# Rotary sines moved: ScalarE copies the projections to SBUF, GpSimd multiplies

## Chip, cores and metric

The kernel runs on the 8 cores of one Trainium2 chip. Each core computes two of the sixteen sequences and shares nothing with the others. The metric is the device time of the slowest core in microseconds.

## What is computed

Sixteen sequences of 256 tokens, 128 channels, all in float32. The input is layer-normalised; from it come two branches. One is a 16-head attention with latent keys and values (here "a"). The other (here "f") has two layers of windowed attention, each with 8 heads of 64, rotary positions, a layer norm and a gated MLP. Their product is added to the input, and a state-space block with a small mixture of experts (here "c") follows. The change touches the rotary part of branch f:

```python
def rotate_half(x):
    x1, x2 = jnp.split(x, 2, axis=-1)
    return jnp.concatenate([-x2, x1], axis=-1)
...
q = l2norm(q) * qs
k = l2norm(k) * ksc
...
q = q * cos * scale + rotate_half(q) * sin * scale
k = k * cos / scale + rotate_half(k) * sin / scale
```

## The kernel before

Channels lie on the 128 partitions, tokens along the free dimension. A core's two sequences are called halves, b = 0 and 1. In a layer l of branch f, step `f_proj(l, b, p)` handles two of the eight heads (pair p of 0 to 3): TensorE computes the queries and keys of the pair, 256 tokens each, into one PSUM bank of 512 columns. Four banks (`bank0` to `bank3`) go round in the order of use, for every step that needs one; a bank is taken again when its readers have signalled `work_read`.

Before, VectorE multiplies the bank by the cosine table into `QK` (L1248) and by the sine table into `sines` (L1249), and signals `turned`. ScalarE waits for `turned`, squares the bank into `squares` for the norms (L943) and gives the bank back. SP waits for `turned` and issues two DMAs that swap neighbouring partitions of `sines` into `swapped` (L1711). GpSimd waits for them, adds `swapped` to `QK` (L1627) and signals `rotated`. `sines` and `swapped` have two buffers a half (`NSIN` = 2), so the third unit waits for the first one's `rotated`. The norms are applied later: `f_norms` sums the squares on TensorE, ScalarE forms the inverse roots, and `k_final` (VectorE) scales the keys after `rotated`. `f_att(l, b, s)` then runs the windowed attention in seven steps: scores on TensorE (L493), masked minimum on VectorE (L1282), exponentials on ScalarE (L981), normalisation on GpSimd (L1653), transposes (L510), a copy on ScalarE (L992), and the product with the values. `f_wo`, `f_ln`, `f_mlp` follow; their shift copies into `hT` (VectorE) feed what comes next.

Branch a has steps of its own: `a_proj` and `a_kv` (projections into a PSUM tensor of four banks, `quad`, copied to `Q4` by ScalarE and to `K4` by VectorE), eight `a_max` (scores, and on VectorE two reductions, L1378), two `a_maxT` (the maxima transposed, copied by ScalarE and spread by four small DMAs, L1732), ten `a_exp` (scores again, exponentials on ScalarE, L1054, product with the values) and `a_out`. All `a_max` and `a_exp` use `quad` in turn.

The order is written out as a string, `MERGE` (L157): each letter takes the next step of half 0 or 1 of branch f, of branch a, of `c_weights` (c), or of 24 dummy products on TensorE (w, L413) that write to a bank and are never read. Every engine walks through the same list and does its own part of each step, strictly in order, held only by semaphores. The steps of block c follow in a list of their own. ScalarE loads a function table whenever a step needs another one than the last (logarithm and exponential, Gelu, Silu).

Of the kernel before, what the change touches and what calls it, by code (L numbers as in the profile page):

```python
# [67 lines left out]
def layout():  # L68
# [47 lines left out]
).split()  # L116

F_NAMES = (
    "ln_rstd shifted squared turned rotated "
    "k_rnorm k_final norms q_rnorm f_v f_v2 f_negmax f_exp f_rsum f_probs f_probsT f_oT "  # L120
    "f_affine x1 c_rstd c_xn f_gelu f_hidden f_res f_silu f_gated "
).split()
# [12 lines left out]
for r in range(PLANES):  # L135
# [19 lines left out]

NWARM = 24
MERGE = (  # L157
    "ww00waww1100a110a1a11a001www10w0ww1ww10ww0a10aw110a1aww011a01a010a11a01w10a10a101a001aw1001ww10a1a00"
    "aw0010a1010a10a10a01010ac010101w"
)  # L160


# [14 lines left out]
def build(nc, x, w, tables, out):  # L177
    place, spans, width = layout()
    ctx = ExitStack()
    with ctx:  # L180
# [689 lines left out]
        def _(act):  # L870
# [64 lines left out]
            def f_proj(l, b, p):  # L935

                log_exp()
                k = l * FP + p

                act.wait_ge(*bank_filled(("f_qk", l, b, p)))  # L940
                t, free = bank_to_read(("f_qk", l, b, p))
                act.wait_ge(S["turned", b], k + 1)
                A(squares[:, b, p, :, :].rearrange("p i t -> p (i t)"), t[:, :], ACT.Square)\  # L943
                    .then_inc(S["squared", b], 1)
                act.wait_ge(S["squared", b], k + 1)
                act.sem_inc(free, 1)  # L946
# [236 lines left out]
        def _(dve):  # L1183
# [54 lines left out]
            def f_proj(l, b, p):  # L1238
                k = l * FP + p
                if p == 1 and l == 0 and b == 0:  # L1240
                    rotary(1)
                    dve.wait_ge(setup, SETUP)
                if k >= NSIN:

                    dve.wait_ge(S["rotated", b], k - NSIN + 1)
                dve.wait_ge(*bank_filled(("f_qk", l, b, p)))
                t, _ = bank_to_read(("f_qk", l, b, p))
                TT(QK[:, p, :, tokens(b)], rows2(t[:, :]), rope[:, l, 0:4:2, :], ALU.mult)  # L1248
                TT(sines[:, b, k % NSIN, :, :], rows2(t[:, :]), rope[:, l, 1:4:2, :], ALU.mult)\  # L1249
                    .then_inc(S["turned", b], 1)  # L1250
            def f_norms(l, b, part):

# [360 lines left out]
        @block.gpsimd  # L1613
        def _(gp):
            for n, (dst, value) in enumerate((
                    (EPS, 1e-5), (HALF_SHIFT, LN_SHIFT / 2), (HALF_SHIFT8, LN_SHIFT / 2 + LN_8),
                    (ONE, 1.0), (UNUSED, 0.0),
                    (hT[:, :, 0:1], 0.0), (VA[:, :, :], 1.0),
                    (cxp[:, :, 0:TAPS - 1], 0.0))):
                gp.memset(dst, value).then_inc(consts, 1)  # L1620
            assert n + 1 == CONSTS

            def f_proj(l, b, p):

                k = l * FP + p
                gp.wait_ge(S["swapped", b, k % NSIN], 32 * (k // NSIN + 1))
                gp.tensor_tensor(QK[:, p, :, tokens(b)], QK[:, p, :, tokens(b)], swapped[:, b, k % NSIN, :, :], ALU.add)\  # L1627
                    .then_inc(S["rotated", b], 1)

            def c_weights():  # L1630

                gp.wait_ge(weights("inp"), 16)
                for i, j in enumerate(range(XCONV, XBC)):
                    rows = W[:, place["inp"][0] + DI + j * 128:place["inp"][0] + DI + j * 128 + 128]
                    gp.tensor_tensor(conv_w[:, i, :, :], conv_w[:, i, :, :],
                                     rows.unsqueeze(1).to_broadcast([128, TAPS, 128]), ALU.mult)\
                        .then_inc(S["conv_weights"], 1)

            def c_weight(n):

                if weights_by(n) == "weights_pool":
                    bb, h = n // MH, n % MH
                    gp.wait_ge(S["cb_prod"], bb + 1)
                    gp.wait_ge(S["decay"], n + 1)
                    gp.tensor_tensor(dec[bb][:, h, :], dec[bb][:, h, :], cbp[:, bb, :], ALU.mult)\
                        .then_inc(S["weights_pool"], 1)

            def f_att(l, b, s):

                if 1 <= s < FP + 1:  # L1650
                    P = pair(MS, b, s - 1).rearrange("p (r k) -> p r k", r=4)
                    gp.wait_ge(S["f_rsum", b], l * FP + s)
                    gp.tensor_tensor(P, P, pair_rows(frs, b, s - 1).unsqueeze(2).to_broadcast([128, 4, 128]), ALU.mult)\  # L1653
                        .then_inc(S["f_probs", b], 1)

            def c_diag(k):

                if k == 0:
                    return
                gp.wait_ge(S["dA"], 1)  # L1660
                bb, h = 2 * k // MH, 2 * k % MH
                blocks = [128, 2, 2, 128]
                gp.tensor_tensor(diag[:, k], ident.unsqueeze(1).unsqueeze(1).to_broadcast(blocks),  # L1663
                                 dt_dA[:, 2 * bb:2 * bb + 2, h:h + 2].rearrange("p i h -> p h i").unsqueeze(3)
                                 .to_broadcast(blocks), ALU.mult).then_inc(S["diag_pool"], 1)

            def c_mix(e):

                gp.wait_ge(S["gates"], NB)
                gp.wait_ge(S["expert"], e + 1)  # L1670
                a, share = rows2(eg[e])[:, 1, :], gt[:, 1, e:e + 1].to_broadcast([128, SEQ])
                if e == 0:
                    gp.tensor_tensor(mix[:, 1, :], a, share, ALU.mult).then_inc(S["mixed_pool"], 1)
                    return
                gp.tensor_tensor(a, a, share, ALU.mult).then_inc(S["shared"], 1)
                gp.wait_ge(S["shared"], e)
                gp.wait_ge(S["mixed_pool"], e)
                gp.tensor_tensor(mix[:, 1, :], a, mix[:, 1, :], ALU.add).then_inc(S["mixed_pool"], 1)

            steps = {  # L1680
                "f_proj": f_proj, "f_att": f_att, "c_weights": c_weights, "c_weight": c_weight, "c_mix": c_mix,
                "c_diag": c_diag,
            }

            run(steps)

        @block.sync
        def _(sp):
            def load(i):

                a, e = spans[i]
                sp.dma_start(W[:, a:e], w[:, a:e]).then_inc(weights_in[i], 16)

            sp.dma_start(x_rows[:, :, :], x).then_inc(S["x_loaded"], 16)
            load(0)
            load(1)
            sp.dma_start(rope0, tables).then_inc(tables_in, 16)
            for i in range(2, 5):
                load(i)

            def f_proj(l, b, p):

                k = l * FP + p
                sp.wait_ge(S["turned", b], k + 1)
                if k >= NSIN:
                    sp.wait_ge(S["rotated", b], k - NSIN + 1)
                row = NB * NSIN * 2 * SEQ
                every_other = [[2 * row, 64], [1, 2 * SEQ]]
                for i in range(2):
                    to, of = swapped[i:, b, k % NSIN, :, :], sines[1 - i:, b, k % NSIN, :, :]  # L1710
                    sp.dma_start(bass.AP(to.tensor, to.offset, every_other),  # L1711
                                 bass.AP(of.tensor, of.offset, every_other)).then_inc(S["swapped", b, k % NSIN], 16)

            def f_v(l, b):

                for j in range(2):
                    sp.wait_ge(S["f_v", b], l * 2 + j + 1)

                    to, of = (slice(0, 64), slice(64, 128))[::1 - 2 * j]
                    sp.dma_start(V2[to, b, :], V[of, 2 * b + j, :]).then_inc(S["f_v2", b], 16)  # L1720

            def f_norms(l, b, part):

                if l == 0 and part == 0 and b == 1:
                    for i in range(5, len(spans)):
                        load(i)

            def a_maxT(b):

                sp.wait_ge(S["m_rows"], b + 1)  # L1730
                for g in range(HG):
                    sp.dma_start(Q4[32 * g + ADH:32 * g + ADH + 1, :, tokens(b)], mx[HG * g:HG * g + HG, b, :])\  # L1732
                        .then_inc(S["m_spread", b], 16)

            def c_end(b):

                sp.wait_ge(S["out_rows"], b + 1)
                sp.dma_start(out[:, 2 * b:2 * b + 2, :], out_rows[:, 2 * b:2 * b + 2, :]).then_inc(S["out_stored"], 16)

            steps = {  # L1740
                "f_proj": f_proj, "f_norms": f_norms, "f_v": f_v, "a_maxT": a_maxT, "c_end": c_end,
            }

            run(steps)
            sp.wait_ge(S["out_stored"], 16 * NB)
# [143 lines left out]
```

## Time and profile before

| what | value |
|---|---|
| time, three runs | 215.0, 234.3, 239.87 us (median 234.3) |
| the profiled execution's own time | 215.03 us |
| its span (first to last instruction), slowest core | 213.2 us |
| spans of the eight cores | 210.6 to 213.2 us |
| mean granted TensorE clock of the cores | 0.971 to 0.992 |
| busy: VectorE, ScalarE, GpSimd | 144.5, 126.3, 60.6 us |

Times in views of the trace are counted from the start of the span of core 7. PE is TensorE's matmul, DVE is VectorE, ACT is ScalarE, POOL is GpSimd, SP issues the DMAs. An arrow in a row names what ended the idle time ahead of an instruction. The 1.8 us between span and time lie around the program.

### The profile page before, as it was taken

Reading aid. Unit: us, or ns where it says so; the run is one execution under the profiler, and the core shown is the slowest. Engines: PE = TensorE matmul, PEld = TensorE weight load, DVE = VectorE, ACT = ScalarE, POOL = GpSimd, SP = SyncE. Lnnn points to the kernel's source line nnn. Section 1 sums busy time; section 2 is a strip of 40 time slices with the busy share of each in tenths; the row PEclk is TensorE's granted clock in tenths of the full one; section 3 lists DMA queues with packets and bytes.
Section 4 is the critical chain, followed back from the end, with each engine's and each line's share of the span. In section 5 each row is a group of like instructions: output and inputs, shape, how many; then the busy total and the mean of one; then the engine's idle time right before and its main releaser. Section 6 shows DMA issues by size and latency. Waiting matters only on the chain.

```text
span 213.2 us, 4135 instructions; the slowest of 8 cores (210.6 to 213.2 us)
## 1 busy us (share of the span) xinstructions
PE 190.7 (89%) x1392; PEld 120.2 (56%) x1392; DVE 144.5 (68%) x406; ACT 126.3 (59%) x292; POOL 60.6 (28%) x70
## 2 busy tenths in 40 slices
PE   6989999977999999999897996999996999998832
PEld 2675555655776757756545653766773544453421
DVE  2694988875757589879745566236566279899972
ACT  3246643798521965665697769641885384832681
POOL 2029240143310000442263103340000004577920
PEclk9999999999999999999999999799998899999995
DMA  5944289930000002023212000000000000000001
GB/s 122 308 180 185 78 188 317 331 82 0 3 3 5 0 0 76 26 103 105 89 58 51 0 3 0 3 2 3 0 2 0 0 0 0 0 5 0 0 2 49
DMA packets 5156, 12.66 MB, mean 59 GB/s; under 512 B 880, under 2 KB 1424, under 8 KB 4880
## 3 DMA queue, kind: packets, MB, share of 16 engines
q1 hardware_dynamic: 5136, 12.41, 18.9%
q8 instruction: 11, 0.18, 0.4%
q14 instruction: 9, 0.07, 0.1%
HBM read 6.87 MB, written 0.26 MB: 33 GB/s over the span
## 4 chain that ended last, share of the span: by engine, by line
PE 65%; DVE 20%; issue 7%; ACT 4%; POOL 2%; DVEq 0%; ACTq 0%; POOLq 0%
PE bank L493 5%; PE quad L394 4%; PE bank L413 4%; PE bank L478 4%; PE bank L672 3%; PE bank L771 3%; PE bank L510 3%; PE quad L635 3%; PE quad L657 3%; DVE MS L1282 3%; PE bank L435 3%; PE bank L580 3%; PE bank L553 3%; PE bank L525 3%; PE bank L436 2%
## 5 line engine op out<-in xcount | busy, mean ns | idle before, releaser
L1627 POOL TENSOR_TENSOR QK<-QK,swapped 128x512 f32<-128x512 f32 x16 | 20.2, 1271 | 57.6 <-DMA swapped<-sines 57.6
L1653 POOL TENSOR_TENSOR MS<-MS,frs 128x512 f32<-128x512 f32 x16 | 16.6, 1039 | 42.6 <-DVE frs L1292 42.6
L981 ACT ACTIVATE MS<-MS,fnm 128x128 f32<-128x128 f32 x64 | 24.8, 388 | 5.1 <-DVE fnm L1282 3.8
L1282 DVE CUSTOM_DVE_ANT_0 MS<-bank,W,qn 128x128 f32<-128x128 f32 x64 | 18.3, 347 | 8.4 <-PE bank L493 8.0
L1378 DVE TENSOR_REDUCE nmax<-quad 128x4 f32<-128x1024 f32 x16 | 18.8, 1220 | 1.6 <-PE quad L635 1.3
L943 ACT ACTIVATE squares<-bank 128x512 f32<-128x512 f32 x16 | 9.6, 597 | 15.9 <-DVE sines L1249 15.7
L1054 ACT ACTIVATE PT<-quad 128x1024 f32<-128x1024 f32 x16 | 15.5, 1018 | 3.1 <-PE quad L657 2.5
L510 PE MATMUL bank<-W,MS 128*128 128x128 f32 x64 | 11.2, 300 | 5.7 <-POOL MS L1653 5.7
L413 PE MATMUL bank<-W 128*128 128x256 f32 x48 | 13.4, 395 | 1.5 <-ACTq L946 0.7
L992 ACT ACTIVATE PP<-bank 128x512 f32<-128x512 f32 x16 | 9.5, 595 | 8.4 <-PE bank L510 8.4
L1248 DVE TENSOR_TENSOR QK<-bank,rope 128x512 f32<-128x512 f32 x16 | 11.0, 687 | 5.0 <-PE bank L436 4.3
L1663 POOL TENSOR_TENSOR QK<-W,dt 128x512 f32<-128x512 f32 x3 | 3.1, 1048 | 37.7 <-ACT dt L1101 37.7
L493 PE MATMUL bank<-QK 64*64 64x128 f32 (+1 forms) x192 | 13.4, 304 | 0.0
L510 PEld LDWEIGHTS bank<-W,MS 128*128 128x128 f32 x64 | 7.3, 147 | 8.7 <-POOL MS L1653 7.2
L981 ACT ACTIVATION_READ_ACCUMULATOR MS<-MS,fnm 128x1 f32 x64 | 11.9, 186 | 0.0
L493 PEld LDWEIGHTS bank<-QK 64*64 64x64 f32 (+1 forms) x192 | 8.1, 149 | 6.0 <-issue 4.0
L1296 DVE COPY squares<-bank 128x256 f32<-128x256 f32 x16 | 6.7, 420 | 6.9 <-PE bank L529 6.6
L580 PE MATMUL bank<-hn,W 128*114 128x256 f32 (+1 forms) x48 | 11.2, 383 | 0.0
L879 ACT ACT_TABLE_LOAD x8 | 10.3, 1283 | 1.4 <-POOL hT L1620 1.1
L1249 DVE TENSOR_TENSOR sines<-bank,rope 128x512 f32<-128x512 f32 x16 | 10.9, 680 | 0.0
L413 PEld LDWEIGHTS bank<-W 128*128 128x128 f32 x48 | 8.2, 189 | 4.5 <-issue 3.8
L886 ACT ACT_TABLE_LOAD x8 | 10.3, 1283 | 0.5 <-ACT K L1121 0.2
(219 smaller groups left out, 428.5 us busy)
## 6 DMA issues: line engine op xcount, KB each, us to landing
swapped<-sines SPq DMA_DIRECT2D x32, 128.0 KB, 2.1
W<-w SPq DMA_DIRECT2D x1, 1562.0 KB, 17.5
W<-w SPq DMA_DIRECT2D x1, 1561.5 KB, 11.8
V<-V SPq DMA_DIRECT2D x8, 128.0 KB, 6.3
W<-w SPq DMA_DIRECT2D x1, 793.5 KB, 6.8
W<-w SPq DMA_DIRECT2D x1, 642.5 KB, 9.8
W<-w SPq DMA_DIRECT2D x1, 544.0 KB, 8.5
W<-w SPq DMA_DIRECT2D x2, 256.0 KB, 6.4
```

Source lines behind the costliest of these rows:

```text
L413: mm(t[:, 0:SEQ], wt("fqk0_0")[:, 0:128], wt("fqk0_0"), start=True, stop=True)
L493: m = mm(t[rows, j * SW:j * SW + SW][:, into], QK[lo:lo + 64, 2 * g + j, 0, tokens(b)][:, q], QK[lo:lo + 64, 2 * g + j, 1, tokens(b)][:, k ...
L510: m = pe.transpose(t[:, i * 128:i * 128 + 128], pair(MS, b, s)[:, i * 128:i * 128 + 128], ident)
L580: m = mm(t[0:HCN[c], half * SEQ:half * SEQ + SEQ], wt(f"w1{l}")[:, a:a + HCN[c]], hn[:, tokens(b)], start=True, stop=True)
L981: m = A(P, P, ACT.Exp, scale=-1.0, bias=pair_rows(fnm, b, s)[:, i:i + 1], accum_out=pair_rows(fsum, b, s)[:, i:i + 1])
L1054: A(PT[:, s % 2, 2 * i:2 * i + 2, :, :].rearrange("p n c q -> p (n c q)"), quad[:, i * 1024:i * 1024 + 1024], ACT.Exp, scale=ADH ** -0.5). ...
L1248: TT(QK[:, p, :, tokens(b)], rows2(t[:, :]), rope[:, l, 0:4:2, :], ALU.mult)
L1249: TT(sines[:, b, k % NSIN, :, :], rows2(t[:, :]), rope[:, l, 1:4:2, :], ALU.mult)\
L1282: dve.tensor_tensor_reduce(pair(MS, b, s)[:, c], t[:, a:a + 128], wt("band")[:, i % 2 * 128:i % 2 * 128 + 128], qn[:, 2 * b + i % 2, h:h + ...
L1378: dve.tensor_reduce(out[:, 2 * i:2 * i + 2, :], quad[:, i * 1024:i * 1024 + 1024].rearrange("p (g t k) -> p g t k", g=2, t=2), AXX, ALU.ma ...
L1627: gp.tensor_tensor(QK[:, p, :, tokens(b)], QK[:, p, :, tokens(b)], swapped[:, b, k % NSIN, :, :], ALU.add)\
L1653: gp.tensor_tensor(P, P, pair_rows(frs, b, s - 1).unsqueeze(2).to_broadcast([128, 4, 128]), ALU.mult)\
```

## The change

ScalarE copies the projections from the bank into `sines` as they are, and signals `copied`; only then does it wait for `turned` and square the bank. VectorE waits for `copied` and does the cosine product alone. GpSimd multiplies `sines` in place by the sine table and signals `sined`, on which SP's swap DMAs now wait. GpSimd's sum of a unit is issued one unit later, behind the next unit's product (the last one in `f_norms`), and waits for `turned` too. The wait for a free buffer moves from VectorE to ScalarE. The order string is another one, with the same steps: it starts with half 1's projections, moves steps of branch a and dummies to other places, and ends with `c_weights`.

```diff
--- before.py
+++ after.py
@@ -116,7 +116,7 @@
 ).split()
 
 F_NAMES = (
-    "ln_rstd shifted squared turned rotated "
+    "ln_rstd shifted squared turned copied sined rotated "
     "k_rnorm k_final norms q_rnorm f_v f_v2 f_negmax f_exp f_rsum f_probs f_probsT f_oT "
     "f_affine x1 c_rstd c_xn f_gelu f_hidden f_res f_silu f_gated "
 ).split()
@@ -155,8 +155,8 @@
 
 NWARM = 24
 MERGE = (
-    "ww00waww1100a110a1a11a001www10w0ww1ww10ww0a10aw110a1aww011a01a010a11a01w10a10a101a001aw1001ww10a1a00"
-    "aw0010a1010a10a10a01010ac010101w"
+    "a110ww0w1wa0wwwa1a0w1a101a00w1w1a0wa0aw0a01w1010101a010a101a010a010a1ww1aa10ww1w0aw11a01a1101ww101a1"
+    "010w1000a00a1010a01000a1w1001w1c"
 )
 
 
@@ -938,7 +938,10 @@
                 k = l * FP + p
 
                 act.wait_ge(*bank_filled(("f_qk", l, b, p)))
+                if k >= NSIN:
+                    act.wait_ge(S["rotated", b], k - NSIN + 1)
                 t, free = bank_to_read(("f_qk", l, b, p))
+                A(sines[:, b, k % NSIN, :, :], rows2(t[:, :]), ACT.Identity).then_inc(S["copied", b], 1)
                 act.wait_ge(S["turned", b], k + 1)
                 A(squares[:, b, p, :, :].rearrange("p i t -> p (i t)"), t[:, :], ACT.Square)\
                     .then_inc(S["squared", b], 1)
@@ -1240,13 +1243,9 @@
                 if p == 1 and l == 0 and b == 0:
                     rotary(1)
                     dve.wait_ge(setup, SETUP)
-                if k >= NSIN:
-
-                    dve.wait_ge(S["rotated", b], k - NSIN + 1)
-                dve.wait_ge(*bank_filled(("f_qk", l, b, p)))
+                dve.wait_ge(S["copied", b], k + 1)
                 t, _ = bank_to_read(("f_qk", l, b, p))
-                TT(QK[:, p, :, tokens(b)], rows2(t[:, :]), rope[:, l, 0:4:2, :], ALU.mult)
-                TT(sines[:, b, k % NSIN, :, :], rows2(t[:, :]), rope[:, l, 1:4:2, :], ALU.mult)\
+                TT(QK[:, p, :, tokens(b)], rows2(t[:, :]), rope[:, l, 0:4:2, :], ALU.mult)\
                     .then_inc(S["turned", b], 1)
             def f_norms(l, b, part):
 
@@ -1623,9 +1622,25 @@
             def f_proj(l, b, p):
 
                 k = l * FP + p
+                gp.wait_ge(setup, SETUP if l > 0 else 2)
+                gp.wait_ge(S["copied", b], k + 1)
+                gp.tensor_tensor(sines[:, b, k % NSIN, :, :], sines[:, b, k % NSIN, :, :], rope[:, l, 1:4:2, :], ALU.mult)\
+                    .then_inc(S["sined", b], 1)
+                if p > 0:
+                    add_swapped(l, b, p - 1)
+
+            def add_swapped(l, b, p):
+
+                k = l * FP + p
                 gp.wait_ge(S["swapped", b, k % NSIN], 32 * (k // NSIN + 1))
+                gp.wait_ge(S["turned", b], k + 1)
                 gp.tensor_tensor(QK[:, p, :, tokens(b)], QK[:, p, :, tokens(b)], swapped[:, b, k % NSIN, :, :], ALU.add)\
                     .then_inc(S["rotated", b], 1)
+
+            def f_norms(l, b, part):
+
+                if part == 0:
+                    add_swapped(l, b, FP - 1)
 
             def c_weights():
 
@@ -1678,7 +1693,7 @@
                 gp.tensor_tensor(mix[:, 1, :], a, mix[:, 1, :], ALU.add).then_inc(S["mixed_pool"], 1)
 
             steps = {
-                "f_proj": f_proj, "f_att": f_att, "c_weights": c_weights, "c_weight": c_weight, "c_mix": c_mix,
+                "f_proj": f_proj, "f_norms": f_norms, "f_att": f_att, "c_weights": c_weights, "c_weight": c_weight, "c_mix": c_mix,
                 "c_diag": c_diag,
             }
 
@@ -1701,7 +1716,7 @@
             def f_proj(l, b, p):
 
                 k = l * FP + p
-                sp.wait_ge(S["turned", b], k + 1)
+                sp.wait_ge(S["sined", b], k + 1)
                 if k >= NSIN:
                     sp.wait_ge(S["rotated", b], k - NSIN + 1)
                 row = NB * NSIN * 2 * SEQ
```

The order strings begin as follows, step by step (a step's numbers are layer, half, part; branch a's count its groups).

```
before: first_x w w f_proj.0.0.0 f_proj.0.0.1 w keep_x w w f_proj.0.1.0 f_proj.0.1.1 f_proj.0.0.2 f_proj.0.0.3
        a_proj f_proj.0.1.2 f_proj.0.1.3 f_norms.0.0.0 a_kv f_norms.0.1.0 a_max.0 f_v.0.1 f_norms.0.1.1 a_max.1
after:  first_x keep_x f_proj.0.1.0 f_proj.0.1.1 f_proj.0.0.0 w w f_proj.0.0.1 w f_proj.0.1.2 w a_proj f_proj.0.0.2
        w w w a_kv f_proj.0.1.3 a_max.0 f_proj.0.0.3 w f_norms.0.1.0 a_max.1 f_v.0.1 f_norms.0.0.0 f_norms.0.1.1
```

Two later parts of the new string, the attention of layer 0 and the projections of layer 1:

```
f_att.0.1.0 w f_att.0.1.1 a_max.3 f_att.0.0.0 w a_maxT.0 f_att.0.0.1 a_max.4 w f_att.0.0.2 a_exp.0 f_att.0.0.3
f_att.0.1.2 w f_att.0.1.3 f_att.0.0.4 f_att.0.1.4 f_att.0.0.5 f_att.0.1.5 f_att.0.0.6 f_att.0.1.6 a_max.5 f_wo.0.0
...
f_proj.1.0.0 f_mlp.0.1.1 f_proj.1.0.1 a_max.7 f_proj.1.1.0 w w f_proj.1.1.1 a_exp.3 a_maxT.1 f_proj.1.1.2 f_proj.1.0.2
w w f_proj.1.1.3 w f_proj.1.0.3 a_exp.4 w f_norms.1.1.0 f_v.1.1 a_exp.5 f_norms.1.0.0 f_norms.1.1.1 a_exp.6 f_att.1.1.0
```

## Rows read from the trace of the kernel before

**Rows 1.** Page, first part: busy us (share of the span) and instructions of each engine.

```profile
PE 190.7 (89%) x1392; PEld 120.2 (56%) x1392; DVE 144.5 (68%) x406; ACT 126.3 (59%) x292; POOL 60.6 (28%) x70
```

**Rows 2.** Busy time by stretch: start:end, length, each engine's busy us (instructions), clock, DMA.

```profile
11.00:40.00 29.00, 28.39 (x189) 17.28 (x188) 23.21 (x45) 14.87 (x33) 10.08 (x8) 1.00 0.65 200
40.00:80.00 40.00, 36.48 (x373) 25.94 (x365) 27.56 (x96) 25.89 (x82) 8.27 (x8) 1.00 0.12 35
80.00:160.00 80.00, 74.52 (x669) 49.71 (x668) 50.09 (x158) 53.45 (x129) 20.85 (x18) 0.98 0.11 35
```

**Rows 3.** Groups by line: names, shapes, count, busy us, mean ns, idle before and releaser.

```profile
L1627 POOL TENSOR_TENSOR QK<-QK,swapped 128x512 f32<-128x512 f32 x16 | 20.2, 1271 | 57.6 <-DMA swapped<-sines 57.6
...
L1653 POOL TENSOR_TENSOR MS<-MS,frs 128x512 f32<-128x512 f32 x16 | 16.6, 1039 | 42.6 <-DVE frs L1292 42.6
...
L413 PE MATMUL bank<-W 128*128 128x256 f32 x48 | 13.4, 395 | 1.5 <-ACTq L946 0.7 <-DVEq L1289 0.4 <-DVEq L1337 0.4
...
L1248 DVE TENSOR_TENSOR QK<-bank,rope 128x512 f32<-128x512 f32 x16 | 11.0, 687 | 5.0 <-PE bank L436 4.3 <-POOL QK L1627 0.4 <-DVE hid L1334 0.2
...
L1249 DVE TENSOR_TENSOR sines<-bank,rope 128x512 f32<-128x512 f32 x16 | 10.9, 680 | 0.0
...
L992 ACT ACTIVATE PP<-bank 128x512 f32<-128x512 f32 x16 | 9.5, 595 | 8.4 <-PE bank L510 8.4
```

**Rows 4.** Chain that ended last: start us, length, what; first and last sine.

```profile
8.37 0.58 PE bank L435 x2
...
8.94 0.43 PE bank L436 x2
...
10.63 0.68 DVE sines L1249
...
105.14 0.61 DVE sines L1249
```

**Rows 5.** Timeline, first burst: start us, length, engine, line, operation.

```profile
8.15 0.60 ACT L916 ACTIVATE xn<-bank 128x512 f32<-128x512 f32 x1
...
12.14 0.69 DVE L1248 TENSOR_TENSOR QK<-bank,rope 128x512 f32<-128x512 f32 x1
...
12.75 0.68 DVE L1249 TENSOR_TENSOR sines<-bank,rope 128x512 f32<-128x512 f32 x1
...
13.35 0.68 DVE L1248 TENSOR_TENSOR QK<-bank,rope 128x512 f32<-128x512 f32 x1
...
13.53 0.60 ACT L943 ACTIVATE squares<-bank 128x512 f32<-128x512 f32 x1 [1.52 <-DVE sines L1249]
...
14.19 1.27 POOL L1627 TENSOR_TENSOR QK<-QK,swapped 128x512 f32<-128x512 f32 x1 [12.56 <-DMA swapped<-sines]
...
20.18 2.42 ACT L1032 ACTIVATE Q<-quad,W 128x512 f32<-128x512 f32 x4
...
24.81 2.48 DVE L1363 COPY K<-quad 128x512 f32<-128x512 f32 x4 [0.18 <-PE quad L609]
```

**Rows 6.** Timeline, layer 0: the issues of the four DMAs of a_maxT.

```profile
62.73 2.61 SPq L1732 DMA_DIRECT2D Q<-mx  x4
```

**Rows 7.** DMA view: issues, count, KB each, median us to landing.

```profile
swapped<-sines SPq DMA_DIRECT2D x32, 128.0 KB, 2.1
...
out<-hid SPq DMA_DIRECT2D x2, 128.0 KB, 1.7
```

**Rows 8.** Timeline, end of the string: a table load, c_weights on VectorE, TensorE's wait.

```profile
158.75 1.28 ACT L886 ACT_TABLE_LOAD   x1
...
159.97 0.48 DVE L1196 TENSOR_SCALAR W<-W 128x128 f32<-128x128 f32 x2
...
161.89 1.36 PE L724 MATMUL bank<-x1T,W 128*128 128x256 f32 x4 [1.73 <-DVE x1T L1357]
```

**Rows 9.** Timeline, last layer: products of two SBUF operands on GpSimd and VectorE.

```profile
189.00 1.95 POOL L1645 TENSOR_TENSOR QK<-QK,PT 128x384 f32<-128x384 f32 x2
...
190.00 1.37 DVE L1545 TENSOR_TENSOR QK<-QK,PT 128x384 f32<-128x384 f32 x1 [0.22 <-DVE K L1520]
```

## The prediction

> **What bounds the kernel now.** The busy times of the page [rows 1] show TensorE at 89% of the span, VectorE at 68%, ScalarE at 59%, GpSimd at 28%. The busy time by stretch [rows 2] shows where the missing 11% of TensorE lies: from 11 to 160 us, which the steps of the order string fill but for its start, it idles 0.62 up to 40 us (the first projections), 3.52 up to 80 (layer 0's attention and MLP) and 5.49 up to 160 (layer 1), together 9.63 us. The stretch from 160 on is work that the change leaves alone. TensorE takes its steps in one written order, so relief of another engine can only come out of these 9.63 us. The 24 dummy products (L413, 48 records [rows 3]) fill gaps as well, but both strings have 24 of them: they move and don't vanish. Last the chain that ended last [rows 4]: VectorE's sine product is on it in five pieces, 0.68 first and 0.61 last, 3.20 us together. That is what taking the sines off VectorE is worth where nothing comes in their place.
>
> **The projections.** VectorE loses 16 sine products of 0.680 (10.9 us), ScalarE gains 16 copies PSUM to SBUF of 128x512 (L992 is that shape: 0.595, so 9.5 us), GpSimd gains 16 products in SBUF [rows 3]. No row shows that product; the nearest are the sum L1627 at 1.271 (two whole operands of 128x512) and L1653 at 1.039 (one operand broadcast). I take 1.27, as both operands are whole, and 1.04 as the other end. Busy time alone would hide all this: ScalarE and GpSimd have room.
>
> The order within a unit decides. Before, VectorE's pairs follow each other at 12.14 and 13.35, 1.2 us a unit, while ScalarE squares the unit before; a square starts 0.10 after the sine (12.75 + 0.68, then 13.53) [rows 5]. Now ScalarE copies, VectorE waits for the copy, and ScalarE's square waits for VectorE's cosine before the next unit's copy may begin on the same in-order queue: 0.60 + 0.10 + 0.69 + 0.10 + 0.60 = 2.09 us a unit, against two pairs of passes, 0.86, on TensorE [rows 4]. A bank stays taken about as long as before, but units no longer overlap. Behind a waiting square stand on ScalarE the next copy and whatever the string puts there; behind that VectorE's next cosine and reduction, and TensorE for banks.
>
> **The first burst, by hand.** (A unit is named layer.half.pair, as 0.1.2.) The first projection starts as before, near 8.3 [rows 4]: x's transposes take the place of two dummies. ScalarE is free at 8.75 [rows 5] plus 0.6 for the kept x, 9.35. Its squares of 0.1.0, 0.1.1, 0.0.0, 0.0.1 and 0.1.2 then end at 11.4, 13.5, 15.6, 17.7 and 19.8. The latents' copy (0.6 like any such) and the four Q4 copies (2.42 [rows 5]) follow to 22.8, the copy of 0.0.2 to 23.4, its cosine to 24.2. TensorE reaches a_kv at 20.9, is let through by the Q4 copies one by one and loses 0.6. VectorE's K4 copies (2.48 [rows 5]) are queued behind the cosine of 0.0.2, so they run 24.2 to 26.75. TensorE has done 0.1.3 at 25.2 and waits for the last K4 copy in a_max.0 until 26.85: 1.65. Together 2.25 instead of 0.62: **+1.6**.
>
> GpSimd in this burst: a product and a sum are 2.54 us a unit, slower than ScalarE's 2.09, and between the end of a sine and its sum lie 2.9 us (10.63 + 0.68 = 11.31 to 14.19 [rows 4, 5]: two DMA issues and the landing, behind the one unit that the sum is held back). Its last sum ends near 35 by this count; the scores of 0.1.0 come after 40. Covered. The 32 swap DMAs stay; on SP they now wait for GpSimd's sine, and a_maxT's DMAs stand behind them in the same queue, which my times for a_exp take along.
>
> **Layer 0, attention to MLP.** The new string has a_max.3, a_max.4, a_maxT.0 and a_exp.0 among the attention steps, where dummies stood. VectorE's reductions for a_max.3 (45.0 to 47.4) stand before its minima of half 0, so ScalarE's exponentials of 0.0 begin at 47.8 and a_maxT.0's copy behind them ends near 49.8. Its four DMAs are issued 0.6 apart (2.61 for four [rows 6]) and land about 1.7 to 2.1 later (other DMAs of up to 128 KB [rows 7]), at 53.5; TensorE is at a_exp.0 at 51.9 and waits 1.6. It waits 1.6 again before the transposes of 0.1.3 (VectorE's scores of 0.1.2 just in front, then GpSimd's normalisation) and 1.2 around a_exp.1 and the layer norms, where the shift of hT sits behind a_max.5's reductions. That is 4.4, against 3.52: **+0.9**. In it: two w1 steps side by side need one table switch and back, two loads of 1.28 fewer [rows 8], hidden now behind w1's own matmuls.
>
> **Layer 1.** Carried on the same way, the waits are 0.8 (1.1.0's cosine is behind a_max.7's reductions until 95.8, so 1.1.1's square ends at 99.3 and only then gives 1.1.2 a bank, for which TensorE comes at 98.6), 1.1 (a_maxT.1's copy ends at 101.7, its DMAs at 105.4, TensorE is at a_exp.4 at 104.3), 1.0 (transposes in half 1), 2.2 (the same in half 0, which runs alone at the end) and 0.9 (last layer norm): 6.0 against 5.5 [rows 2]: **+0.5**. GpSimd's sum of 1.0.1 ends 0.4 us before ScalarE's copy of 1.0.3 needs the buffer: covered, narrowly.
>
> **The end of the string.** c_weights stood between the last MLP and f_end; VectorE's products there and ScalarE's table load lie in front of x1, while TensorE idles 1.73 [rows 8]. At the end of the string they are hidden behind TensorE's three 512-wide dummy products. But log_exp is now loaded before the second half's square, which takes back most: **-0.4**.
>
> **A rule against it.** VectorE's product of two SBUF operands of 128x384 took 1.37 us, begun at 190.00 while GpSimd held two such until 190.95; a whole 128x512 one from PSUM takes 0.687 [rows 3, 9]. The Trainium skill ("SBUF — State Buffer", section "SBUF: two separate sides") says that VectorE with two SBUF inputs and GpSimd take one port pair in turns, each for a whole instruction; the row agrees. By it GpSimd's 20 us more could hold up the few VectorE operations that read SBUF alone, and the sum would be 221 (the third rival); with none of them meeting it stays 217.6. The cosine reads PSUM and one SBUF operand, so I count nothing for it.
>
> **Sum.** 1.6 + 0.9 + 0.5 - 0.4 = +2.6 us on the profiled execution's 215.0: **217.6 us** (+1.2%). The median of the runs shown, 234.3, is of executions that spread from 215.0 to 239.9, far wider than anything worked out here; I forecast against the profiled one. Bounds: with GpSimd's product at 1.04 nothing above changes; each hand count of a wait may be off by a half, some 4 us over about ten waits, so 213 to 222.
>
> **Rivals.**
> - *Faster: the new string fits.* Dummies lie where I find waits (six in layer 1's projections instead of one), and VectorE gets its 0.6 us a unit back. For it: the 3.20 us on the chain. Then the sines leave the chain (-3.2) and the end of the string gives most of its 1.73 [rows 8], 1.5: 215.0 - 4.7 = 210.3. Against it: the 2.09 us a unit, which no order of steps shortens. Chance 0.22.
> - *Slower: GpSimd becomes late.* Its queue waits for a swap's DMA with the next sine behind it; where two units of one half follow each other, the next sine covers 1.27 of the 2.9 and 1.65 us are idle. Place: layer 1, between 1.1.0 and 1.0.3, with 0.4 us to spare. It decides once a sum is more than 0.4 late; from there each of the last four units costs ScalarE's copy, and so TensorE's bank, about 1.65: 217.6 + 6.6 = 224. Against it: GpSimd idles 57.6 us before its sums [rows 3]. Chance 0.2.
> - *Port.* VectorE's layer-norm product, rope and hT shifts wait for a GpSimd product each time they meet, up to 1.27: three meetings, 217.6 + 3.8 = 221. Against it: the layer norms of layer 0 run while GpSimd has nothing. Chance 0.08.
>
> **How the numbers follow.** Forecast 0.5, rivals 0.22, 0.2 and 0.08. About 2%, 4.3 us, is what a measurement of this kernel tells from no change. Faster by more than that (under 210.7): most of the first rival, 0.2. Slower (over 219.3): the second, half of the third, and the upper quarter of the forecast, 0.33. Within: 0.47. The range that leaves out no more than 2 in 10 runs from 209 to 225; the forecast's own is 213 to 222.
>
> **What would show it.** VectorE's busy time falls to about 133.6 us, ScalarE's becomes 126.3 + 9.5 - 3 x 1.28 = 132, GpSimd's 81. In the first burst copy, cosine and square must repeat every 2.1 us; if squares come at 1.2, my serial unit is wrong. TensorE should idle before a_max.0 with a K4 copy as releaser, and before a_exp.0 and a_exp.4 for DMAs. If its idle time from 11 to 160 is below 9 us, the first rival holds; if ScalarE's copies wait for GpSimd's sums, the second; if VectorE's two-operand products lengthen, the third.

## The result and the profile after

The changed kernel is slower: 238.29 us median of 4 runs (237.36 to 239.91) beside 224.68 (215.00 to 239.87) for the kernel before, a ratio of 1.105 [1.095, 1.114]. The ratio compares only the runs that count as fast for their kernel (215.0 and 215.05 us before, 236.8 to 238.4 after), so it is larger than that of the medians. A second set on another chip gave 237.85 beside 214.99, 1.103 [1.099, 1.108]. The forecast was 217.6, and 225 the top of its range.

The spans of the profiled execution's cores, with the granted clock, show that two things happened:

```profile
core 0: 235.6 us, clock 0.851
core 1: 234.6 us, clock 0.853
core 2: 220.5 us, clock 0.981
core 3: 221.8 us, clock 0.965
core 4: 234.3 us, clock 0.860
core 5: 234.8 us, clock 0.854
core 6: 222.3 us, clock 0.966
core 7: 220.9 us, clock 0.974
```

Pairs of cores (0 and 1, 4 and 5) stand at a clock near 0.85 and need 14 us more than the others, and the slowest core sets the time. In every execution of this work a core is either at 0.871 and below ("fallen") or at 0.935 and above ("at full clock"), the two cores of a pair always together, so the two effects can be told apart. (At full clock means without the fall; these cores too have short stretches at the 1.2 GHz level: core 7 is at 0.50 from 50 to 52 us.)

- **At full clock** the changed kernel's cores take 220.5 us (median of 14), those of the kernel before 211.6 (all runs beside the experiments): +8.9.
- **Fallen pairs** need 234.8 us. In the kernel before 24 of 244 pairs had fallen, in the changed one 13 of 20 and, on the other chip, 12 of 24, with at least one pair in each of its 11 executions. So 14 us come on top in every run. A fallen pair of the kernel before takes 232.3 us (median of 48 cores), 21 more than one at full clock: where a pair has fallen in both, the two kernels are only 2.5 us apart.

Core 0, by stretches of 2 us (columns as in [rows 2]; the third from the end is the granted clock), shows where it falls:

```profile
8.00:10.00 2.00, 1.91 (x9) 1.73 (x10) 0.79 (x2) 1.74 (x3) 0.00 (x0) 1.00 1.00 320
10.00:12.00 2.00, 2.00 (x11) 1.77 (x10) 0.78 (x2) 1.05 (x3) 1.27 (x1) 1.00 0.79 292
12.00:14.00 2.00, 2.00 (x10) 1.71 (x10) 0.69 (x1) 1.13 (x3) 1.26 (x1) 0.93 0.48 185
14.00:16.00 2.00, 2.00 (x6) 1.01 (x5) 1.74 (x3) 1.12 (x3) 1.63 (x2) 0.81 0.35 131
```

TensorE has been busy without a gap from the first projection on; within 12 to 14 us its clock goes from the 2.4 GHz level to 0.81 of it. It is back at 1.00 from 180 to 200 us. Cores 3 and 7 of the same execution are as busy (2.00 of 2.00 in each of these stretches) and stay at 1.00, so unbroken work alone does not decide it.

Now a core at full clock. Core 7 by the stretches of [rows 2]:

```profile
11.00:40.00 29.00, 26.44 (x161) 15.94 (x159) 18.27 (x23) 15.51 (x29) 19.27 (x16) 1.00 0.44 139
40.00:80.00 40.00, 35.34 (x382) 23.56 (x380) 27.11 (x101) 24.68 (x86) 8.32 (x8) 0.96 0.27 81
80.00:160.00 80.00, 71.65 (x646) 47.33 (x643) 43.64 (x146) 51.67 (x128) 30.73 (x26) 0.98 0.11 35
```

TensorE idles 2.56, 4.66 and 8.35 us, together 15.57 instead of the 9.61 of [rows 2] (9.63 in the prediction's sum). Its waits in these stretches, by line, releaser, us in total, times and longest:

```profile
PE bank L510 <- POOL MS L1668: 5.8, 5, 2.2
PE quad L609 <- ACT Q L1035: 1.4, 1, 1.4
PE bank L646 <- DVE nmax L1377: 1.4, 1, 1.4
PE quad L635 <- DVE K L1362: 1.1, 1, 1.1
PE bank L493 <- DVEq L1288: 1.0, 1, 1.0
PE quad L657 <- DMA Q<-mx: 0.9, 1, 0.9
PE bank L563 <- DVE hT L1192: 0.8, 1, 0.8
PE bank L553 <- DVE squares L1295: 0.7, 1, 0.7
...
```

L609 is a_kv, L635 the scores of a_max.0, L646 a_maxT's transposes, L657 a_exp, L493 the local scores, L510 their transposes, L553 w_o, L563 the layer norm. The groups that answer to [rows 3], on the same core:

```profile
L1248 DVE TENSOR_TENSOR QK<-bank,rope 128x512 f32<-128x512 f32 x16 | 11.0, 690 | 18.6 <-ACT sines L944 18.4
...
L944 ACT ACTIVATE sines<-bank 128x512 f32<-128x512 f32 x16 | 9.6, 600 | 3.1 <-PE bank L436 1.6 <-ACT squares L946 0.9 <-ACT mx L1044 0.2
L946 ACT ACTIVATE squares<-bank 128x512 f32<-128x512 f32 x16 | 9.6, 598 | 15.7 <-DVE QK L1248 15.7
...
L1627 POOL TENSOR_TENSOR sines<-sines,rope 128x512 f32<-128x512 f32 x16 | 20.6, 1292 | 38.1 <-ACT sines L944 38.1
L1637 POOL TENSOR_TENSOR QK<-QK,swapped 128x512 f32<-128x512 f32 x16 | 20.2, 1270 | 3.9 <-DMA swapped<-sines 3.9
```

VectorE's cosines idle 18.6 us ahead of ScalarE's copies, ScalarE's squares 15.7 ahead of the cosines: the two engines take turns. GpSimd's sums hardly wait for transfers any more (3.9 instead of 57.6).

### The profile page after: what moved, and what is told of

Its sections match the earlier page's. It is cut to its first block, busy times and chain, and to the rows that moved or that the text cites. A ratio compares the mean times of both kernels' runs of the same rounds, so it can differ in the third digit from the quotient of the medians.

```text
span 235.6 us, 4162 instructions; the slowest of 8 cores (220.5 to 235.6 us)
## 1 busy us (share of the span) xinstructions
PE 213.9 (91%) x1392; PEld 132.4 (56%) x1392; DVE 137.1 (58%) x390; ACT 131.9 (56%) x305; POOL 80.7 (34%) x86
## 4 chain that ended last, share of the span: by engine, by line
PE 63%; DVE 16%; ACT 6%; issue 6%; DMA 4%; POOL 1%; SPq 1%; DVEq 0%; ACTq 0%
PE bank L580 5%; PE bank L493 5%; PE quad L657 4%; PE bank L672 4%; PE bank L553 4%; DVE MS L1281 4%; PE bank L510 4%; PE quad L635 3%; DMA MS<-tables 3%; PE bank L478 3%; PE bank L771 3%; PE bank L588 3%; PE bank L525 3%; PE bank L435 2%; PE bank L468 2%
## 5 line engine op out<-in xcount | busy, mean ns | idle before, releaser
L1627 POOL TENSOR_TENSOR sines<-sines,rope 128x512 f32<-128x512 f32 x16 | 20.6, 1291 | 43.5 <-ACT sines L944 35.0
L510 PE MATMUL bank<-W,MS 128*128 128x128 f32 x64 | 12.6, 331 | 4.4 <-POOL MS L1668 4.4
L413 PE MATMUL bank<-W 128*128 128x256 f32 x48 | 15.9, 439 | 0.0
L493 PE MATMUL bank<-QK 64*64 64x128 f32 (+1 forms) x192 | 15.3, 338 | 0.6 <-DVEq L1288 0.6
L493 PEld LDWEIGHTS bank<-QK 64*64 64x64 f32 (+1 forms) x192 | 9.2, 167 | 7.5 <-issue 5.1
L944 ACT ACTIVATE sines<-bank 128x512 f32<-128x512 f32 x16 | 9.6, 599 | 6.0 <-PE bank L436 3.9
L510 PEld LDWEIGHTS bank<-W,MS 128*128 128x128 f32 x64 | 8.2, 161 | 7.7 <-POOL MS L1668 6.1
L580 PE MATMUL bank<-hn,W 128*114 128x256 f32 (+1 forms) x48 | 12.2, 417 | 0.0
L657 PE MATMUL quad<-Q,K 32*128 32x256 f32 x128 | 11.2, 458 | 1.0 <-DMA Q<-mx 1.0
L635 PE MATMUL quad<-K,Q 32*128 32x256 f32 x128 | 11.2, 458 | 0.5 <-DVE K L1362 0.5
```

Of the source, the lines that this page charges most:

```text
L413: mm(t[:, 0:SEQ], wt("fqk0_0")[:, 0:128], wt("fqk0_0"), start=True, stop=True)
L493: m = mm(t[rows, j * SW:j * SW + SW][:, into], QK[lo:lo + 64, 2 * g + j, 0, tokens(b)][:, q], QK[lo:lo + 64, 2 * g + j, 1, tokens(b)][:, k ...
L510: m = pe.transpose(t[:, i * 128:i * 128 + 128], pair(MS, b, s)[:, i * 128:i * 128 + 128], ident)
L580: m = mm(t[0:HCN[c], half * SEQ:half * SEQ + SEQ], wt(f"w1{l}")[:, a:a + HCN[c]], hn[:, tokens(b)], start=True, stop=True)
L635: m = mm(quad[:, g * 512 + qt * SEQ:g * 512 + qt * SEQ + SEQ], Q4[32 * g:32 * g + 32, a, q0:q0 + 128], K4[32 * g:32 * g + 32, a, bb * SEQ: ...
L657: m = mm(quad[:, g * 512 + c * SEQ:g * 512 + c * SEQ + SEQ], K4[32 * g:32 * g + 32, a, k0:k0 + 128], Q4[32 * g:32 * g + 32, a, bb * SEQ:bb ...
```

## Experiments

Two measures are given for each kernel: the median span of its cores at full clock (before: 211.6) and the fallen pairs among all. The rate of fallen pairs differs between chips, so that of the kernel before beside it is given: chip A 11 of 92, B 1 of 28, C none of 28, D 6 of 28, E 6 of 68. Ten of chip A's executions are a run of the kernel before, unaltered (control), to see whether pairs fall without the change: 5 of its 40 did.

**The two halves of the change, chip A.** Engines stands here for the code of ScalarE, VectorE, GpSimd and SP, order for the string. The changed engines in the order of before, and the old engines in the new order:

```diff
 # engines_only: after.py with the order string of before
-    "a110ww0w1wa0wwwa1a0w1a101a00w1w1a0wa0aw0a01w1010101a010a101a010a010a1ww1aa10ww1w0aw11a01a1101ww101a1"
-    "010w1000a00a1010a01000a1w1001w1c"
+    "ww00waww1100a110a1a11a001www10w0ww1ww10ww0a10aw110a1aww011a01a010a11a01w10a10a101a001aw1001ww10a1a00"
+    "aw0010a1010a10a10a01010ac010101w"
 # order_only: before.py with the same lines exchanged the other way
```

> The changed engine code with the old order string. Theory S (the serial unit: ScalarE copies, waits for VectorE's cosine, squares, 2.1 us a unit): the old string puts projections closer together, so full-clock cores take 221 us or more. Theory O (the new order string is the cost, the engine code is hidden): 211 to 214.

> The engine code of before with the new order string. Theory O: full-clock cores take about what the changed kernel's do, 219 to 222 us. Theory S: the string was not the cost; with overlapping units of 1.2 us it takes 211 to 215.

engines_only: 229.2 us (+17.6), 1 of 16 fallen. order_only: 218.4 (+6.8), 2 of 16. So the new engines alone are far worse, the new order alone is a loss too, and the new order wins back 8.7 of what the engines cost. TensorE's largest waits in order_only (core 2, 11 to 160 us) are, to 0.3 us, those of the changed kernel's core 2, but for a_kv (1.4) and a_max.0 (1.1):

```profile
PE bank L510 <- POOL MS L1653: 4.9, 3, 2.2
PE quad L657 <- DMA Q<-mx: 2.3, 2, 1.4
PE bank L646 <- DVE nmax L1378: 1.4, 1, 1.4
PE bank L493 <- DVEq L1289: 1.3, 2, 1.0
PE bank L563 <- DVE hT L1189: 1.1, 2, 0.8
PE bank L553 <- DVE squares L1296: 0.7, 1, 0.7
...
```

The waits in the two layers therefore come with the order, those in the first burst (1.4 + 1.1) with the engines.

**The closed chain.** ScalarE squares straight after its copy; VectorE's cosine waits for the square and frees the bank:

```diff
 # ScalarE, f_proj
-                act.wait_ge(S["turned", b], k + 1)
                 A(squares[:, b, p, :, :].rearrange("p i t -> p (i t)"), t[:, :], ACT.Square)\
                     .then_inc(S["squared", b], 1)
-                act.wait_ge(S["squared", b], k + 1)
-                act.sem_inc(free, 1)
 # VectorE, f_proj
-                dve.wait_ge(S["copied", b], k + 1)
+                dve.wait_ge(S["squared", b], k + 1)
...
                     .then_inc(S["turned", b], 1)
+                dve.wait_ge(S["turned", b], k + 1)
+                dve.sem_inc(free, 1)
```

> The changed kernel, but ScalarE squares the bank right after its copy, and VectorE's cosine comes last and gives the bank back: ScalarE no longer waits for VectorE in a unit. Theory S: units repeat every 1.2 to 1.3 us and full-clock cores come down from 221 to 212 to 216 us. Theory O: no more than 2 us are gained, 219 to 221.

> The changed engines in the order of before, with one difference: ScalarE takes the square straight after its copy, VectorE's cosine product comes last and frees the bank, so the three reads of a bank by two engines are no longer a closed chain of 2.09 us for each unit (ScalarE 1.2 us, VectorE 0.69 us can overlap between units). Compare with engines_only (229.2 us on cores at full clock). If the closed chain is what the old order can't bear, full-clock cores come back to 212 to 218 us. If the order alone is what is wrong (GpSimd's later sines and sums, late transfers), they stay at 226 to 230.

square_first (chip A): all 16 pairs fell, 234.4 us, so it said nothing of the chain at full clock. square_first_old_order (chip B) has the string of before as well: 226.5 instead of 229.2, none of 16 fallen. The chain costs 2.7 us there, not 11 to 17.

**Start, dummies, GpSimd's product, chip B.** One begins the order with the first 18 letters of before (the other steps follow as in the new order), one leaves out the first seven dummies, one GpSimd's product, so that its output is no longer right:

```diff
 # after_old_head
-    "a110ww0w1wa0wwwa1a0w1a101a00w1w1a0wa0aw0a01w1010101a010a101a010a010a1ww1aa10ww1w0aw11a01a1101ww101a1"
+    "ww00waww1100a110a1wwawa11a00w1w1a0wa0aw0a01w1010101a010a101a010a010a1ww1aa10ww1w0aw11a01a1101ww101a1"
 # no_first_dummies, TensorE, warm_step
                 t, free = next_bank()
+                if i < 7:
+                    return
 # no_sine_product, GpSimd, f_proj
-                gp.tensor_tensor(sines[:, b, k % NSIN, :, :], sines[:, b, k % NSIN, :, :], rope[:, l, 1:4:2, :], ALU.mult)\
-                    .then_inc(S["sined", b], 1)
+                gp.sem_inc(S["sined", b], 1)
```

> The changed kernel, whose order begins with the first 18 entries of the order of before (two dummies ahead of the first projection, half 0 first); the rest keeps the new order. About low clock: in the changed kernel 13 of 20 pairs of cores fell to a granted clock of 0.81, in engines_only 1 of 16. If the way in which TensorE's first 10 us are filled brings the fall, at most 4 of 16 pairs fall here; if ScalarE's and GpSimd's part in the burst brings it, about 10 of 16 fall again. On cores at full clock: 219 to 223 if the order's start is worth nothing, 224 to 229 if the old start is what cost engines_only its time.

> The changed kernel without its first seven dummy products (about 3 us of TensorE that nothing reads), so TensorE waits in the first burst for ScalarE to free banks instead of running dummies. If unbroken work of TensorE from 7.9 us on brings the fall to 0.81, at most 4 of 16 pairs fall; if the other engines bring it, 9 or more of 16 fall. Full-clock cores: 218 to 222, unless windows at clock 0.5 follow the waits, then 222 to 226.

> The changed kernel with GpSimd's product with the sines left out (the copies are moved as they are, 16 operations of 1.27 us gone; the output is wrong for that). GpSimd then touches the operands 1.3 us less per unit and the transfers start 1.4 us earlier. If GpSimd's hold on memory ahead of VectorE matters (rope tables 2.30 us instead of 0.88), VectorE's sum goes from 137 to under 135. If GpSimd's lateness matters, full-clock cores fall from 220.5 to 214 to 217; if the closed chain of copy, cosine and square is all, they stay at 219 to 221. Low clock: if GpSimd's part in the burst brings the fall, at most 4 of 16 pairs; otherwise 9 or more.

after_old_head: 229.0 us, 1 of 16 fallen. The old start alone undoes all that the new order had won back, and the fall with it. no_first_dummies: 220.8, 4 of 24 fallen. no_sine_product: 220.4, 8 of 24 fallen. GpSimd's 20 us of work, gone, change the full-clock time by 0.1; 8 of 24 lies between the two shares named beforehand, so whether the product has a part in the fall stays open. Its hold on memory is real all the same: the four operations that build the rope tables (L1228, smallest, median and largest ns), the second pair of which meets GpSimd's products, in the changed kernel (core 7) and without the product (core 0):

```profile
L1228 DVE TENSOR_SCALAR rope<-MS,W x4: 482/690/1485, 8.8 to 15.5; 128x512 f32<-128x512 f32 x4
```

```profile
L1228 DVE TENSOR_SCALAR rope<-MS,W x4: 477/482/487, 9.1 to 16.0; 128x512 f32<-128x512 f32 x4
```

**The fall again, and the fourth corner, chip C.** after_again is the changed kernel unaltered. order_extra_copies gives order_only a busier ScalarE in layer 0; after_new_head has the first 18 letters of the new order and the rest of the old; square_first_no_dummies joins two edits above.

```diff
 # order_extra_copies: order_only, ScalarE, f_proj
                 t, free = bank_to_read(("f_qk", l, b, p))
+                if l == 0:
+                    A(squares[:, b, p, :, :].rearrange("p i t -> p (i t)"), xn[:, :], ACT.Identity)\
+                        .then_inc(S["copied", b], 1)
+                    act.wait_ge(S["copied", b], k + 1)
                 act.wait_ge(S["turned", b], k + 1)
 # after_new_head
+    "a110ww0w1wa0wwwa1a00111a001w10w0ww1ww10ww0a10aw110a1aww011a01a010a11a01w10a10a101a001aw1001ww10a1a00"
+    "aw0010a1010a10a10a01010ac010101w"
```

> The changed kernel once more, unaltered, beside the next three on one chip. If the fall to a granted clock of 0.81 belongs to this kernel, at least 7 of 16 pairs of cores fall again and full-clock cores stand at 219 to 222 us; if it belonged to the chip or the hour, no more pairs fall than in the kernel before (1 in 10).

> The old engines in the new order (order_only, 218.4 us at full clock, 2 of 16 pairs fallen), and for each of layer 0's eight units one copy more by ScalarE, 128x512 from SBUF to SBUF, whose result the square then overwrites. If TensorE's unbroken start brings the fall only together with a busier ScalarE, at least 6 of 16 pairs fall here; if it needs GpSimd's product, or VectorE relieved, at most 3. Full-clock cores: 218 to 221.

> The changed kernel's engines; the first 18 entries of the order are the new ones, the rest is that of before. The fourth corner beside engines_only (old start, old rest: 229.2 us at full clock), after_old_head (old start, new rest: 229.0) and the changed kernel (new, new: 220.5). If the start alone is worth those 8.5 us, full-clock cores come to 219 to 222. If the new rest costs what order_only showed (4 us more idle in the two layers' attention), they come to 215 to 218. If only the whole new order suits the new engines, 226 or more. Low clock: with the new start 7 or more of 16 pairs if the start is the trigger.

> The changed engines and order, with ScalarE's square straight after its copy (chain opened) and without the first seven dummies. Square_first itself fell to low clock on every core, so its time at full clock is unknown. If the closed chain costs the 2.6 us of idle that it adds in the front, full-clock cores come to 217 to 218.5; if not, 220 to 221. Low clock: with gaps in TensorE's first 10 us at most 4 of 16 pairs, unless a busier ScalarE is enough, then 10 or more.

after_again: 220.6 us, 12 of 24 fallen, where none of 28 fell in the kernel before. order_extra_copies: 218.2, 19 of 24. after_new_head: 229.1, 10 of 16: the new start brings the fall without the rest, but no time; only start and rest together do (220.5). square_first_no_dummies: 219.7, 5 of 20. Opening the chain is worth 1.1 here (220.8 without dummies alone), between the 2.6 and the nothing that were expected.

**The waits ahead of a_exp, chip D.** a_exp.0 goes four places later, a_exp.4 three; the same with the old engines; and all three mends together.

```diff
 # after_exp_later; order_exp_later is order_only, mended is square_first_no_dummies with this string
-    "a110ww0w1wa0wwwa1a0w1a101a00w1w1a0wa0aw0a01w1010101a010a101a010a010a1ww1aa10ww1w0aw11a01a1101ww101a1"
+    "a110ww0w1wa0wwwa1a0w1a101a00w1w1a0wa0aw001w1a010101a010a101a010a010a1ww1aa10ww1w0w11a0a1a1101ww101a1"
```

> The changed kernel with two entries of the order moved back: a_exp.0 four places later (behind three attention entries and a dummy), a_exp.4 three places later. In the changed kernel TensorE waits 1.4 us for nmax and 1.4 us for the transfer mx to Q ahead of a_exp.0, and 1.0 us for the transfer ahead of a_exp.4. If these waits are cost, they vanish and full-clock cores come from 220.5 to 217 to 218.3. If they only stand where something else is late, the time is lost a few entries later and cores stay at 220 to 221.

> The same two moves in order_only (old engines, new order, 218.4 us at full clock). If the waits are cost, 215 to 216.3; if they only show it, 218 to 219.

> The change with all three mended: ScalarE squares straight after its copy, the first seven dummies are gone, a_exp.0 and a_exp.4 stand later. Full-clock cores: 216 to 217.5 if the gains add (220.5, less 1 as in square_first_no_dummies, less 2.5 to 3.5 for the waits), 219 to 220 if they don't. Pairs at low clock: about 1 in 4, as without the dummies. Not under 212: the kernel before stays faster in every theory.

227.5 us with 11 of 24 fallen, 223.1 with 11 of 20, 224.5 with 12 of 24: all three slower than the string that they mend. In order_exp_later (core 2, 11 to 180 us) the waits for the transfer are gone, but the transposes wait 6.6 instead of 4.9 and the norms 1.0 for squares:

```profile
PE bank L510 <- POOL MS L1653: 6.6, 4, 2.5
PE bank L646 <- DVE nmax L1378: 1.4, 1, 1.4
...
PE bank L446 <- ACT squares L943: 1.0, 1, 1.0
...
```

So taking these waits away gains nothing; none of the three had been expected to lose. Part of the loss is clock: core 2 of order_exp_later is at 0.50, the 1.2 GHz level, from 56 to 64 us, where core 2 of order_only is at 1.00, and its cores 3 and 4, which have another such stretch near 110 us, take 227.0 us instead of 221.5. In after_exp_later TensorE (core 7) waits 3.2 us before layer 1's norms for ScalarE's square, a wait that the changed kernel, with a_exp.4 in front of these norms, does not have. order_exp_later's fallen pairs were against the theory so far, that the fall needs a busier ScalarE.

**What brings the fall, chip E.** Three kernels with the old engines: order_only again; order_extra_copies without the first seven dummies; the kernel before with the same eight copies.

```diff
 # before_extra_copies: before.py, ScalarE, f_proj (order_again: order_only unaltered;
 # extra_no_dummies: order_extra_copies with the cut of no_first_dummies)
+                if l == 0:
+                    A(squares[:, b, p, :, :].rearrange("p i t -> p (i t)"), xn[:, :], ACT.Identity)\
+                        .then_inc(S["copied", b], 1)
+                    act.wait_ge(S["copied", b], k + 1)
```

> order_only once more: old engines, new order. If the fall needs the new start and a busier ScalarE together, at most 1 pair in 4 falls, near the rate of the kernel before in these runs; if the new start alone brings it and order_only's 2 of 16 was a quiet chip, half the pairs or more. Full-clock cores again 217 to 220.

> order_extra_copies (19 of 24 pairs fell) without the first seven dummies: ScalarE's eight additional copies stay, TensorE gets gaps in its first 16 us. If the unbroken start is needed, at most 1 pair in 4 falls; if the busier ScalarE is enough, 3 in 4 again.

> The kernel before with the same eight additional copies by ScalarE in layer 0 and nothing else. If the fall needs the new start, no more pairs fall than in the kernel before beside it; if a busier ScalarE is enough with any order, half or more. Full-clock cores 211 to 213, as the copies lie beside other work.

order_again: 218.4 us, 15 of 28 fallen, time 1.102 [1.096, 1.109] of the kernel before: the new order does it with the old engines too, and as the fall comes at 12 to 16 us, it is the order's start. The 2 of 16 before was on another chip. extra_no_dummies: 216.7, 5 of 24. before_extra_copies: 211.9, 1 of 48, time 1.000 [0.997, 1.003]. A busier ScalarE alone brings nothing; whether it makes the fall likelier with the new start (19 of 24 on chip C, all 16 in square_first on A) is not settled, as the chips differ. From 12 to 14 us, order_again's fallen core 0 and the same core of before_extra_copies, which has a gap there:

```profile
12.00:14.00 2.00, 2.00 (x11) 1.60 (x10) 2.00 (x5) 0.81 (x3) 0.00 (x0) 1.00 0.51 193
14.00:16.00 2.00, 2.00 (x6) 0.99 (x5) 1.97 (x5) 0.54 (x1) 1.73 (x2) 0.83 0.57 212
```

```profile
12.00:14.00 2.00, 1.54 (x8) 1.02 (x7) 2.00 (x4) 1.11 (x3) 0.11 (x1) 1.00 0.43 165
14.00:16.00 2.00, 1.97 (x8) 1.43 (x8) 2.00 (x4) 1.78 (x3) 1.36 (x2) 1.00 0.53 197
```

Over all kernels: with the new start 117 of 212 pairs fell; with the new start less its first seven dummies 26 of 92 (12 of them in mended, on chip D); with the start of before and some edit 3 of 96. On chip D leaving out the seven dummies did not help: 12 of 24 pairs fell in mended, 11 of 24 in after_exp_later. No kernel of these beats the one before; before_extra_copies equals it.

## Why the prediction was wrong

**The first burst held in sum.** The serial unit of 2.09 us showed: copies begin at 9.19, 11.33 and 13.40, squares at 10.62, 12.69 and 14.76. TensorE idles 2.56 us up to 40 where 2.25 was forecast, 1.4 in a_kv and 1.1 in a_max.0 where 0.6 and 1.65 were. The end of the string held too: TensorE waits 1.3 there (L729, for ScalarE's squares) instead of 1.73, the forecast -0.4. ScalarE's and GpSimd's busy times came out as forecast, 131.6 and 80.8 us; VectorE's is 136.8 instead of 133.6.

**Layer 0's sum held, its parts did not.** 4.66 us against 4.4. The transposes wait 2.5 instead of 1.6, and a_maxT.0's wait of 1.4 for VectorE's reduction (L646) was not in the working. Core 7 shows no wait for the spread transfers in layer 0; core 2, which stays at clock 1.00 there, waits 1.4 for them where 1.6 was forecast, 1.7 for transposes, and idles 5.18.

**Layer 1 is the term of the sum that was mis-sized:** 8.35 us against 6.0, so +2.9 where +0.5 was forecast. The four kinds of wait that were worked out came close (projections 1.0 for 0.8, transfers 0.9 for 1.1, transposes 3.4 for 3.2, layer norm 0.8 for 0.9). The hand count missed the others: local scores 1.0 and w_o 0.7, both for VectorE, and smaller ones. order_only has both waits, so they come with the string.

**Idle time is not all.** By that count idle time rises by 6.0 us instead of 3.0; on core 7 the span rises by 7.7 (213.2 to 220.9), of which 1.4 are TensorE's own busy time (190.7 to 192.1); on core 2 it rises by 8.9, of which 3.1 are (188.6 to 191.7). The sum has no term for that, as both kernels issue the same 1392 products; why they take longer is not shown. The cores' medians at full clock, 211.6 to 220.5, say +8.9, of which the engines' part, order_only to the changed kernel, is 2.1.

**The step that failed worst** is the sentence that sets aside the spread of the runs shown, 215.0 to 239.9, and forecasts against the profiled one. The runs near 234 and 240 us are those with a fallen pair: of the 61 executions of the kernel before whose cores are on record, the 20 above 230 us have one and the 41 others, all below 217, have none. How often a pair falls depends on the kernel. The prediction even named the new start, "x's transposes take the place of two dummies" and the projections that follow, and saw no price in it. Runs show what the working left out: a fallen pair costs 14 us, and the new start raises the share of fallen pairs from 1 in 10 to more than 1 in 2, so that none of the changed kernel's 11 executions was without one.

**The rivals.** "The string fits" is out: idle time did not fall below 9. "GpSimd late" is out: without its product the time is the same within 0.1 us, sums wait only 3.9 us, and ScalarE's copies (L944) wait for no sum. "Port" lands on 221 by numbers, but not by cause: VectorE's rope tables lengthen from 0.88 to 2.30 us, and taking that back moves nothing. The Trainium skill ("SBUF — State Buffer", section "SBUF: two separate sides") says that of a VectorE operation that needs the shared port pair and a GpSimd one the first holds it for its whole instruction and the other waits; the row agrees (0.48 us becomes 1.49 beside GpSimd's 1.29), and its price lies beside other work.

**What stays open.** Why only the whole new order suits the new engines (220.5) while either half of it with the old other half gives 229, is shown only in part. From 11 to 160 us TensorE idles 20.0 us in engines_only (core 4), 21.7 in after_old_head (core 0) and 20.7 in after_new_head (core 0), beside 15.6 in the changed kernel. Added are waits of 2.3 to 2.8 us before layer 0's sums of squares (L446; two with the old start, one in after_new_head) and, with the old rest, waits of 2.7 and 1.5 us for ScalarE's squares (L949) among layer 1's projections. This fits projections that stand closer than units that take turns can follow, but that is argued: opening the chain in the old order took back only 2.7 us. Nor is it settled what in the new start brings the fall: leaving out dummies made it rarer on chips B, C and E (14 of 68) and not on D (12 of 24), and engines_only fell in 1 of 16 pairs with a busy TensorE in the same stretch.

## What to carry to other kernels

An order of steps that was written for one division of work is part of that division: price a new one by walking every queue through every stage, since here the waits that the walk found were right to 0.3 us in layer 1 and those that it missed made the miss at full clock. Where runs of a kernel spread in two groups, look at each core's granted clock before setting one group aside, and ask what the edit does to TensorE's first stretch of unbroken work. A smooth start can be worse than one with gaps: taking seven dummies out cost no time at full clock (220.8 beside 220.5), and on three of four chips fewer pairs fell.

## What was not expected of the hardware

The granted clock falls to 0.81 of the 2.4 GHz level by pairs of cores, on either die, after TensorE has been busy without a gap since the first projection, and stays there, but for a stretch at 0.50 near 160 us, until between 170 and 180 us. Other cores with the same unbroken work do not fall. The Trainium skill ("TensorE: Matmul & The Clock Gate", section "Seeing it yourself") describes a limiter that takes a whole die to 13/16 of the clock, which is 0.81; the level agrees, but here two cores of a die can fall while the other two stay, in the profiled execution at 0.965 and above. How often it happens differs by chip (kernel before: none of 28 pairs on chip C, 6 of 28 on D) and by kernel on one chip (C: none of 28 before, 19 of 24 in order_extra_copies).
